# Sparse scatter of expert scores: one 64-row matmul per token, or one 128-row block-diagonal matmul for two tokens

## What was changed

The matmul takes all 128 rows: U as it was, and RS, a copy of R widened to 32 columns, in which the first 16 columns are R with rows 64 to 127 zeroed and the last 16 are R with rows 0 to 63 zeroed. So one matmul serves token n of both tiles, 128 matmuls a pair instead of 256. ScalarE makes RS from R by two activations for each quarter of 32 tokens, scaled by a column of 0 and 1. VectorE makes U and R in quarters. A PSUM bank now holds 16 tokens of both tiles, so that combine has to wait for all eight banks. finish(0) moves behind one_hots(1), WT takes the place of wqT, and the loads of w2 count on another semaphore.

```diff
+            def spread(i, n):
+                act.wait_ge(s["u_ready"], i * 4 + n + 1)
+                part = slice(32 * n, 32 * n + 32)
+                for tl in range(2):
+                    last = nc.scalar.activation(RS[:, tl, :, :, part].rearrange("p a v n -> p (a v) n"),
+                                                R[:, :, :, part].rearrange("p a v n -> p (a v) n"),
+                                                ACT.Identity, scale=half_mask[:, tl:tl + 1])
+                last.then_inc(s["r_spread"], 1)
...
-                a_evac(i)
+                spread(i, 0)
+                spread(i, 1)
+                a_evac(i, 0)
+                spread(i, 2)
+                a_evac(i, 1)
+                spread(i, 3)
+                a_evac(i, 2)
+                a_evac(i, 3)
...
                 for j in range(8):
-                    half, tl, n0 = group(j)
-                    if j % 4 == 0:
-                        pe.wait_ge(s["u_ready"], i * 2 + half + 1)
+                    if j % 2 == 0:
+                        pe.wait_ge(s["r_spread"], i * 4 + j // 2 + 1)
                     later(pe, s["a_evac"], i * 8 + j - 1)
-                    rows = slice(SEL * tl, SEL * tl + SEL)
-                    for n in range(n0, n0 + 32):
-                        mm = nc.tensor.matmul(ABANK(j)[:, 16 * (n - n0):16 * (n - n0) + 16], U[half][rows, :, n],
-                                              R[rows, :, :, half * 64 + n].rearrange("p a v -> p (a v)"), start=True, stop=True)
+                    for n in range(16):
+                        mm = nc.tensor.matmul(ABANK(j)[:, 32 * n:32 * n + 32], U[j // 4][:, :, 16 * (j % 4) + n],
+                                              RS[:, :, :, :, 16 * j + n].rearrange("p t a v -> p (t a v)"), start=True, stop=True)
...
+                if i == PAIRS - 1:
+                    pe.wait_ge(s["w_made"], i * 8 + POOL_PARTS)
+                    pe.wait_ge(s["w_shared"], 8 - POOL_PARTS)
+                else:
+                    pe.wait_ge(s["w_made"], i * 8 + 8)
                 for tl in range(2):
-                    if i == PAIRS - 1:
-                        pe.wait_ge(s["w_made"], i * 8 + 2 * tl + 2)
-                        pe.wait_ge(s["w_shared"], 2 * tl + 2)
-                    else:
-                        pe.wait_ge(s["w_made"], i * 8 + 2 * tl + 6)
...
-                nc.vector.tensor_tensor(R[:, 0], eh[:], ph16[:, None, :].to_broadcast([P, EHI, P]), ALU.mult)
-                nc.vector.tensor_tensor(R[:, 1], eh[:], pl16[:, None, :].to_broadcast([P, EHI, P]), ALU.mult)\
-                    .then_inc(s["u_ready"], 1)
-                low_hot(1).then_inc(s["u_ready"], 1)
+                later(dve, s["r_spread"], i * 4)
+                products(0).then_inc(s["u_ready"], 1)
+                for n in range(1, 4):
+                    low_hot(n)
+                    products(n).then_inc(s["u_ready"], 1)
...
                 choose(i + 1, i * per + (FOLD_END + per))
+                one_hots(i + 1, i * per + (FOLD_END + per + LINKS_CHOOSE))
                 finish(i)
-                one_hots(i + 1, i * per + (FOLD_END + per + LINKS_CHOOSE))
```

More of the change, by code:

```diff
@@ L69 @@
 CENTRE_LAG, IOTA_AT, IOTA_PARTS = 3, 8, 16
-CONSTS = {"iota": P, "upto": EXPERTS * EXPERTS, "first": EXPERTS, "ids": TILES, "before": P}
+CONSTS = {"iota": P, "upto": EXPERTS * EXPERTS, "first": EXPERTS, "ids": TILES, "before": P, "half": 2}
 NAR = 4
@@ L214, in build @@
             at += width
-        iota, first_slot = parts["iota"], parts["first"]
+        iota, first_slot, half_mask = parts["iota"], parts["first"], parts["half"]
         upto = parts["upto"].rearrange("p (e f) -> p e f", e=EXPERTS)
@@ L323, in build @@
         R = sb("R", [P, 2, EHI, P], F16)
+        RS = sb("RS", [P, 2, 2, EHI, P], F16)
         iota_v = shared[:].bitcast(U16).rearrange("p (v n) -> p v n", v=P)
@@ L326, in build @@
         AR = [sb(f"AR{i}", [P, 2, EHI, 32]) for i in range(NAR)]
-        WT = sb("WT", [P, EHI, 2 * P])
+        WT = wqT[:].rearrange("p a d -> p (a d)").rearrange("p (v n) -> p v n", v=EHI)
         S0, S1 = pb("S0", [P, 2, 512]), pb("S1", [P, 2, 512])
@@ L360, in ABANK, with tokens, both, two @@
             return [PT1, B6][j % 2][:]
-        def group(j):
-            return j // 4, (j // 2) % 2, 32 * (j % 2)
-        def pair_col(j):
-            half, tl, n0 = group(j)
-            return P * tl + 64 * half + n0
+        def tokens(j):
+            return slice(16 * j, 16 * j + 16)
+        def both(mem, j):
+            return mem.rearrange("p v (t n) -> p v t n", t=2)[:, :, :, tokens(j)]
+        def two(a):
+            return a.rearrange("p v (t n) -> p v t n", t=2)
         s = {n: sem(n) for n in (
-            "x_loaded0 x_loaded1 x_loaded2 first_loaded small_loaded moe_loaded peer_loaded ctx_loaded0 ctx_loaded1 w1_loaded w2_loaded "
+            "x_loaded0 x_loaded1 x_loaded2 first_loaded small_loaded moe_loaded peer_loaded ctx_loaded0 ctx_loaded1 w1_loaded "
             "consts_set bo_scaled bo_added iota_set wva_set tanh_set "
@@ L390, in build @@
             "projected prod_ready var_done vps_ready fold_pool keys_ready bias_keys m_done m_copied "
-            "sim_done sim_evac fs_ready ef_ready code_ready ct_done ru_ready u_ready g_done g_evac a_done a_evac a_added "
+            "sim_done sim_evac fs_ready ef_ready code_ready ct_done ru_ready u_ready r_spread g_done g_evac a_done a_evac a_added "
             "w_made a_summed w_shared po_done out_stored "
@@ L439, in expert_load @@
                 sp.dma_start(w1[:, f], dram["w1"][:, f]).then_inc(s["w1_loaded"], 16)
-                sp.dma_start(w2[:, e], dram["w2"][:, e]).then_inc(s["w2_loaded"], 16)
+                sp.dma_start(w2[:, e], dram["w2"][:, e]).then_inc(s["moe_loaded"], 16)
             quarters = [slice(PH // 4 * n, PH // 4 * (n + 1)) for n in range(4)]
@@ L498, in build @@
         N_FIRST, N_SMALL = 8, 6
-        N_MOE = 6
+        N_MOE = 6 + EXPERTS
         @block.gpsimd
@@ L693, in weights @@
                     if j > 0:
-                        c0 = pair_col(j - 1)
                         pool.wait_ge(s["a_added"], i * 8 + j)
-                        nc.gpsimd.tensor_tensor(WT[:, :, c0:c0 + 32], AR[(j - 1) % NAR][:, 0], G[:, :, c0:c0 + 32],
+                        nc.gpsimd.tensor_tensor(both(WT, j - 1), two(AR[(j - 1) % NAR][:, 0]), both(G[:], j - 1),
                                                 ALU.mult).then_inc(s["w_made"], 1)
@@ L858, in gelus, with a_evac @@
                                          ACT.Gelu_apprx_tanh).then_inc(s["g_evac"], 1)
-            def a_evac(i):
-                for j in range(8):
+            def spread(i, n):
[6 more added lines that the diff above has]
+                last.then_inc(s["r_spread"], 1)
+            def a_evac(i, quarter):
+                for j in range(2 * quarter, 2 * quarter + 2):
                     act.wait_ge(s["a_done"], i * 8 + j + 1)
                     later(act, s["w_made"], i * 8 + j + 1 - NAR)
-                    nc.scalar.activation(AR[j % NAR][:], ABANK(j).rearrange("p (n a v) -> p a v n", a=2, v=EHI),
+                    nc.scalar.activation(AR[j % NAR][:].rearrange("p a v (t n) -> p (a v) t n", t=2),
+                                         ABANK(j).rearrange("p (n t c) -> p c t n", t=2, c=2 * EHI),
                                          ACT.Copy).then_inc(s["a_evac"], 1)
@@ L1131, in _ @@
                     pe.wait_ge(s["moe_loaded"], 16 * N_MOE)
-                    pe.wait_ge(s["w2_loaded"], 16 * EXPERTS)
                     pe.wait_ge(s["eb_ready"], 1)
@@ L1908, in one_hots, with low_hot, products @@
                 high_hot = links.mark(nc.vector.tensor_tensor(eh[:], ehi[:, None, :].to_broadcast([P, EHI, P]), iota_a, ALU.is_equal))
-                def low_hot(half):
-                    return nc.vector.tensor_tensor(U[half][:], elo[:, None, 64 * half:64 * half + 64].to_broadcast([P, P, 64]), iota_v,
-                                                   ALU.is_equal)
+                def low_hot(n):
+                    part = slice(32 * (n % 2), 32 * (n % 2) + 32)
+                    return nc.vector.tensor_tensor(U[n // 2][:, :, part], elo[:, None, 32 * n:32 * n + 32].to_broadcast([P, P, 32]),
+                                                   iota_v[:, :, part], ALU.is_equal)
+                def products(n):
+                    part = slice(32 * n, 32 * n + 32)
+                    for a, p16 in enumerate((ph16, pl16)):
+                        last = nc.vector.tensor_tensor(R[:, a, :, part], eh[:, :, part],
+                                                       p16[:, None, part].to_broadcast([P, EHI, 32]), ALU.mult)
+                    return last
                 low_hot(0)
@@ L1927, in shared_weights @@
                 for j in range(POOL_PARTS, 8):
-                    c0 = pair_col(j)
                     a = AR[j % NAR]
@@ L1932, in shared_weights @@
                     dve.wait_ge(s["a_summed"], j - POOL_PARTS + 1)
```

(5 more changed lines are left out.)

## The computation

```python
scores, pk = jax.lax.top_k(all_scores, TOPK)             # TOPK = 8, 8 heads: 64 picks a token
indices = jnp.take_along_axis(all_indices, pk, axis=-1)  # of 1024 experts
wd = down_embed[indices]
wu = up_embed[indices]
h = jnp.einsum('bnd,bnhkd->bnhk', x, wd)
h = gelu_new(h)
h = jax.nn.softmax(scores, axis=-1) * h
out = jnp.einsum('bnhk,bnhkd->bnd', h, wu)
```

## Where the time went without the edit

| | before |
|---|---|
| time, median of 3 runs | 781.59 us (780.48 to 785.98) |
| the profiled execution's time, its span | 781.62 us, 779.6 us |
| busy over the span: PE, DVE, ACT, POOL | 85%, 71%, 55%, 53% |
| scatter(0), from the chain: first matmul, end | 710.77, 733.67 us |
| scatter(1), from the chain: first matmul, end | 747.64, 770.69 us |
| 750 to 756 us: PE busy, matmuls, granted TensorE clock | 6.00 us, 70, 0.50 |
| 708 to 714 us: granted TensorE clock | 0.99 |

### One profiled run, no edit

How to read it: one execution, slowest core, us unless ns; L and a number is a source line. 1 busy time by engine, 2 the same in 40 slices (tenths; PEclk the granted TensorE clock), 3 DMA queues, 4 the chain that set the end, 5 groups by cost and what they waited for, 6 DMA issues and landing times.

```text
span 779.6 us, 20968 instructions; the slowest of 8 cores (744.5 to 779.6 us)
## 1 busy us (share of the span) xinstructions
PE 660.3 (85%) x6600; PEld 574.7 (74%) x6600; DVE 557.2 (71%) x2040; ACT 426.8 (55%) x1113; POOL 409.9 (53%) x666
## 2 busy tenths in 40 slices
PE   4999999999985079999994888998998999918988
PEld 3888877777764079999994677777777777706978
DVE  3788788888865456666663778888888886389852
ACT  2887787777762034444441677777777776111131
POOL 5333766676665555555543556667777643301521
PEclk9999999999996589999997899999999999856565
DMA  3222222310100012222251122221111100000000
GB/s 85 53 60 62 53 81 58 86 24 18 19 15 12 14 51 73 72 69 72 68 62 42 49 55 71 65 58 55 28 27 31 29 18 2 1 0 1 1 8 7
DMA packets 38397, 32.32 MB, mean 41 GB/s; under 512 B 8992, under 2 KB 32291, under 8 KB 38291
## 3 DMA queue, kind: packets, MB, share of 16 engines
q1 hardware_dynamic: 30928, 21.33, 10.4%
q0 software_dynamic: 6368, 8.89, 5.7%
q10 hardware_dynamic: 995, 0.77, 0.4%
HBM read 23.79 MB, written 7.18 MB: 40 GB/s over the span
## 4 chain that ended last, share of the span: by engine, by line
PE 56%; DVE 22%; issue 9%; ACT 5%; another core or an unknown queue 3%; POOL 2%; DVEq 1%; DMA 1%; SPq 0%; ACTq 0%; POOLq 0%
PE S L1115 8%; PE S L928 8%; PE B L1126 8%; DVE E L1365 5%; PE PT L945 4%; PE B L983 3%; ACT G L738 3%; DVE mx L1354 3%; PE B L1239 3%; PE PT L1239 3%; PE B L908 2%; PE B L975 2%; DVE xn L1296 2%; PE B L909 2%
## 5 line engine op out<-in xcount | busy, mean ns | idle before, releaser
L928 PE MATMUL S<-Kbd,G 128*128 128x308 f32 x512 | 164.2, 445 | 18.2 <-ACT G L738 13.0
L928 PEld LDWEIGHTS S<-Kbd,G 128*128 128x128 f32 x512 | 89.5, 194 | 43.8 <-ACT G L738 19.5
L738 ACT ACTIVATE G<-B,bq 32x128 f32<-32x128 f32 x256 | 91.9, 359 | 52.0 <-PE B L918 41.9
L768 ACT ACTIVATE PTs<-PT 128x512 f32<-128x512 f32 (+1 forms) x192 | 95.5, 525 | 29.3 <-PE PT L945 26.1
L1365 DVE TENSOR_TENSOR E<-S,mx 128x512 f32<-128x512 f32 (+1 forms) x256 | 108.7, 467 | 0.2
L1354 DVE TENSOR_REDUCE mx<-S 128x8 f32<-128x616 f32 x128 | 100.1, 782 | 11.1 <-PE S L928 8.8
L612 POOL DMA_INDIRECT Xg<-x_rows,order x71 | 71.8, 1011 | 67.2 <-PE PT L1104 56.8
L746 ACT ACTIVATE E<-E 128x616 f32<-128x616 f32 x128 | 86.6, 711 | 4.9 <-DVE E L1365 2.7
L571 POOL TENSOR_TENSOR Kbd<-XK,hmask 128x308 f32<-128x308 f32 x64 | 45.0, 704 | 78.4 <-ACT XK L719 78.0
L967 PE MATMUL B<-Vbd,PTs 128*64 128x18 f32 x2048 | 81.7, 211 | 4.0 <-issue 2.0
L967 PEld LDWEIGHTS B<-Vbd,PTs 128*64 128x64 f32 x2048 | 73.0, 139 | 13.4 <-issue 7.7
(11 more groups left out here) (229 smaller groups left out, 1321.1 us busy)
## 6 DMA issues: line engine op xcount, KB each, us to landing
y_rows<-ysb SPq DMA_DIRECT2D x71, 64.0 KB
w<-in_w SPq DMA_DIRECT2D x16, 256.0 KB, 4.5
ctxT<-in_ctxT SPq DMA_DIRECT2D x64, 58.0 KB
X<-in_x SPq DMA_DIRECT2D x8, 256.0 KB, 4.3
x_rows<-shared SPq DMA_DIRECT2D x32, 64.0 KB, 2.5
Xg<-x_rows,order POOLq DMA_INDIRECT x71
id_rows<-ids,row_u POOLq DMA_INDIRECT x64
YG<-y_rows,slot_i POOLq DMA_INDIRECT x64
```

Source lines behind the costliest of these rows:

```text
L738: cp = nc.scalar.activation(QZ[tile.par][rows, q, :], B6[rows, 0:P], ACT.Identity, bias=bq[l][rows, 0:1])
L768: nc.scalar.activation(PTs[q][0:rows, 0:blocks, :], PTB[b][0:rows, 0:blocks * P].rearrange("p (h n) -> p h n", h=blocks), ACT.Copy).then_i ...
L928: mm = nc.tensor.matmul(SB[b][:, q % 2, 0:QH * LK], QZ[tile.par][:, q, :], Kbd[tile.par][:].rearrange("p h k -> p (h k)"), start=True, sto ...
```

## A guess before measuring

Where the change acts, TensorE was taken to bound: 10.9 us off pair 1's scatter, plus 2 for its earlier start, less 1.8 before combine and 1 for waits, gives 10.1 us, 781.6 to 771.5 us, range 764 to 776.5.

## Timing with the edit

The kernel now needs 1.1% less time.

The changed kernel takes 772.63 us (median of 4 runs, 771.83 to 776.01); the kernel before, run beside it, 781.11 us. The ratio is 0.9886, 95% interval 0.9837 to 0.9936: about 1.1% faster. The profiled execution took 772.5 us with a span of 770.6 us, against 779.6 us before. Core 5 is now the slowest, before it was core 7, so stretches are compared from the first cast of codes on VectorE (`eu`, pair 0) of the slowest core: 703.68 us before and 701.75 us after.

A forecast was written before the change was run, and what follows sets the result against it.

The forecast's parts named there:

- A matmul with twice the rows and columns costs about the same: Pair 1's scatter: 128 matmuls of 95 ns instead of 256 of 90 ns, 12.2 instead of 23.05 us, 10.9 us less.
- The other side: Scatter matmuls: each costs 187 ns like combine's float32 ones, 24 us for 128, nothing saved, about 783 us; no separate chance.
- TensorE sets the pace in pair 1: Pair 1's scatter: TensorE's 3.0 us a quarter against some 2.7 us on ScalarE or VectorE, 1 us allowed for a wait.
- 1.8 us of new wait before the last combine: Before pair 1's combine: last bank's evacuation of 0.67 us, addition and product of 0.42 us each, with releases, no longer hidden.
- Pair 1's scatter starts about 2 us earlier: Way to pair 1's scatter: shorter waits and the moved finish(0), less about 0.9 us for the spread, give about 2 us.
- that first part: Before pair 1's codes: 2.29 us of VectorE idle time and finish(0), about 0.6 us, come off the way.
- The second part: Behind the gelus of pair 1: ScalarE's spread takes back about 0.9 us before the scatter starts.
- The sum: Whole kernel: 10.9 + 2 - 1.8 - 1 = 10.1 us gained, 781.6 becomes 771.5 us.

## Afterwards

### Why the prediction was right, and where a step of it failed

The main cause of the gain is that pair 1's scatter (the stretch of small matmuls that spreads each token's 64 picks over 1024 experts), which nothing hides, has half as many matmuls at almost the same price each: 256 of 90 ns were 23.05 us, 128 of 97 ns are 12.39 us. With every token's two matmuls separate again and all the rest of the change kept, that scatter took 21.8 us and the kernel 784.9 us, as long as the kernel before (ratio 0.9998, 0.9957 to 1.004), against 772.63 us with the change.

- **A matmul with twice the rows and columns costs about the same: held.** 95 ns had been assumed, 97 were measured. The forecast read this from 90 ns a matmul at a granted clock of 0.50 and 99 ns for the first 32 at a higher one. That row was weak, as the clock over these 32 was only 0.55. The same bank of pair 0 is the better one: 3.18 us for its 32 at a clock of 0.99, about 2.8 us for each later one at 0.50, so the faster clock did not make them quicker. The runs show what sets the price: the load of the stationary operand, whose 128 float16 elements lie 128 bytes apart in U. With 16 of the 32 columns left out a matmul still took 94 ns; with the same 128 elements read in a row it took 57 ns, and the recorded weight load fell from 235 to 120 ns. What made the first bank slower than the rest was not tested. The Trainium skill's "TensorE: Matmul & The Clock Gate", section "LDWEIGHTS (loading the stationary operand)", says that a load goes by its columns and not by its rows; the trace agrees, 235 ns for 128 rows and 231 ns for 64. The Trainium skill's "SBUF — State Buffer", section "Door 1: The DMA port swizzle", has lines of 16 bytes in SBUF and a penalty for each access that crosses to a new one. By that rule elements 128 bytes apart pay it every time, and the trace agrees (97 ns, against 57 in a row).
- **The other side, 187 ns a matmul and no gain: did not come.** That bound came from a float32 matmul with 128 columns of its own; 97 ns were measured.
- **TensorE sets the pace in pair 1, with 1 us allowed for waits on ScalarE or VectorE: the allowance wasn't needed.** The eight banks (groups of 16 matmuls, each emptied by ScalarE) follow each other without a gap, the first after 1.73 us, the others after 1.5 us each. VectorE needed 2.7 us a quarter, ScalarE's two spreads took 1.31 us a quarter and its two evacuations some 1.4 us, together 2.7 us, under TensorE's 3.0 us.
- **1.8 us of new wait before the last combine: held,** 1.68 us, an evacuation of 0.61, an addition and a product of 0.44 us each and their releases. Combine itself took 6.75 instead of 5.99 us, which had not been in the sum: in its second half the granted clock was 0.58, before it was 0.74; why was not tested.
- **Pair 1's scatter starts about 2 us earlier: this step failed, it started 1.1 us later** (45.08 us behind pair 0's codes, before 43.96). It had two parts. The codes of pair 1 were to come 2.9 us earlier, since VectorE no longer waits 2.29 us for the exponential and the finish of pair 0 moved back. The wait did go, but from pair 0's codes to pair 1's it took 37.31 us instead of 36.97. VectorE's two additions for the candidate sums went from 1.59 to 6.35 us: with a bank every 1.5 us instead of 2.8, GpSimd's own additions and products ran without a pause beside them, and VectorE ended 0.55 us after the last of them. With GpSimd made to wait once, until these sums were made, they took 1.62 us, the stretch 32.6 to 32.9 us on all eight cores and the kernel 768.5 us. The Trainium skill's "SBUF — State Buffer", section "Who interferes with whom", says that a VectorE instruction with two SBUF inputs contends with a GpSimd instruction that reads SBUF. The trace agrees, with 6.0 to 6.3 us for the blocked addition on six cores and 0.97 and 1.82 us on the two others. The same section of the Trainium skill says that "Issue order, not op shape, decides who blocks"; no run here shows it.
- **The gain in that first part had been sized too small.** Without the collision the stretch is 4.2 us shorter than before (32.8 against 36.97 us on the slowest core), not 2.9. Before the change VectorE also waited 1.00 us for the combine of pair 0, as its finish stood ahead of pair 1's codes. And its last operations before the codes, from the sum of the exponentials on, took 4.5 us beside GpSimd's last products; behind the change GpSimd is done by then, and they take 3.3 us.
- **The second part, 0.9 us lost to the spread behind the gelus: near in size, wrong in cause.** It came out at 0.78 us. TensorE had stood idle for 6.89 us before the late codes, its granted clock was 0.50 from 739 to 743 us, and the matmuls before the gelus took 524 ns each instead of 386. Where the sums were quick and the idle time was 2.13 us, in the kernel with the pause, the clock was 1.00 there, a matmul took 386 ns and the stretch 6.76 us, spread included, against 6.99 us before the change.
- **The sum.** 10.1 us had been forecast, 781.6 to 771.5 us; the measured medians are 8.5 us apart, at 772.63 us. The stage gave 7.1 us: 10.66 from the scatter, less 0.34 for the late codes, 0.78 behind them, 1.68 for the new wait and 0.76 for the slower combine, before rounding. The rest is that the slowest core of the profiled run reached this stage 1.9 us sooner, which differs by 2.1 us between profiles of any kernel here. That the forecast came so near is in part luck: a scatter that started 1.1 us later instead of 2 us earlier, and a combine 0.76 us longer, were balanced by 1 us of unused allowance and by this entry of 1.9 us.

Where pair 0's gain went: its scatter also shrank, from 22.9 us to 12.4 us, but VectorE's choice of pair 1's experts sets the time there, so only the waits on that path and the slowing beside GpSimd could come back, and the collision took these. The shorter scatter of pair 0 is needed all the same: with the two matmuls separate again and the rest kept, the stretch took 39.9 us, as pair 1's codes then waited 5.31 us behind the combine of pair 0.

### What to carry to other kernels

The small matmuls here, each with a new stationary operand, cost the load of that operand, so merging two of them into one with twice the rows and columns nearly halved the time (23.05 to 12.39 us). Look also at how the operand lies in memory, for reading it in a row took 40 of 97 ns off. That kernel did not do the scatter, though, and what it costs VectorE to write U in that order was not measured. When a faster engine takes the pauses out of another one's work, look at what those pauses let through: a single wait of 0.68 us on GpSimd took 4.5 us off VectorE's way to pair 1's codes. And count only what the engine that sets the end gives back: pair 0's scatter became 10 us shorter, but the stretch it lies in became 4.2 us shorter with the pause and 0.3 us longer without it.

### What the runs showed of the hardware that was not expected

- One addition of VectorE that takes 0.35 to 0.4 us alone took up to 6.3 us beside a row of GpSimd instructions of 0.7 to 1.0 us each. It didn't slip in between two of them but waited for the end of the row, on six cores of eight; on the two others, in the same program, it was through in 0.97 and 1.82 us. With weights read in a row GpSimd was just as busy (0.71 to 0.91 us back to back), yet the slower addition took 0.87 to 0.89 us on all eight cores; with 16 columns it was long on five (5.8 to 6.0 us) and 0.4 to 2.6 us on three. What decides between the two outcomes was not found; the pause removes the bad one.
- The distance between the elements of a stationary operand, 128 bytes or in a row, is worth 97 against 57 ns for a float16 matmul with 32 columns. The granted clock made no difference there: 57 ns at 1.00 and at 0.50, and in the changed kernel the second bank took 1.54 us at 0.99, the later ones 1.50 to 1.53 us at 0.50.
- The granted clock fell to 0.50 in the scatter although TensorE showed no idle time (3.00 of 3.00 us busy from 714 to 717 us), with 16 and with 32 columns a matmul.
